# Five butterfly levels moved from GpSimd to VectorE, stage one's up picks packed into 26 steps, and both ends reordered

**Trace summary.** The page is one execution under the profiler, slowest core; times in us unless marked ns, Lnnn a source line. Parts: engine busy times, 40 slices in busy tenths (PEclk is TensorE's granted clock), DMA queues, the critical chain, the costliest instruction groups (busy, mean ns, idle before and its releaser), DMA issues.

```text
span 413.7 us, 8569 instructions; the slowest of 8 cores (408.1 to 413.7 us)
## 1 busy us (share of the span) xinstructions
PE 378.4 (91%) x2173; PEld 341.6 (83%) x2173; DVE 344.7 (83%) x843; ACT 225.7 (55%) x573; POOL 229.1 (55%) x242
## 2 busy tenths in 40 slices
PE   6798988999799999899879989999999999889995
PEld 6797978999699778677656989999998997668774
DVE  3679997877666999999976689988776798999996
ACT  2323476686476466556432313778785765546560
POOL 2766553889975878788411100023425258776971
PEclk9899989999899999999999999999999999999999
DMA  7506782775745555455460122636674552454442
GB/s 183 165 1 182 242 246 60 215 238 151 210 142 173 145 158 152 151 172 185 128 204 0 54 102 79 230 120 211 206 215 126 168 164 78 129 158 133 148 135 101
DMA packets 30064, 62.67 MB, mean 151 GB/s; under 512 B 9682, under 2 KB 10322, under 8 KB 30016
## 3 DMA queue, kind: packets, MB, share of 16 engines
q1 hardware_dynamic: 20512, 54.05, 41.5%
q0 software_dynamic: 9504, 8.08, 7.5%
HBM read 79.21 MB, written 9.44 MB: 214 GB/s over the span
## 4 chain that ended last, share of the span: by engine, by line
DVE 28%; PE 26%; issue 21%; ACT 14%; DMA 5%; POOL 4%; DVEq 1%; ACTq 1%; POOLq 0%; SPq 0%
PE B L1031 16%; ACT w L531 6%; DVE rows L861 5%; DVE B L877 5%; DMA raw<-weights 5%; ACT hot L569 4%; PE O L1079 4%; DVE w L907 3%; DVE hid L884 2%; POOL w L411 2%; PE O L1031 2%; DVE i L744 1%; PE O L1166 1%; ACT hval L576 1%; DVE v L735 1%
## 5 line engine op out<-in xcount | busy, mean ns | idle before, releaser
L1031 PE MATMUL O<-w,hs 128*128 128x512 f32 x576 | 135.1, 392 | 8.6 <-DVE hs L890 6.4
L1031 PE MATMUL B<-xT,w 128*128 128x384 f32 x768 | 140.5, 339 | 0.0
L1031 PEld LDWEIGHTS O<-w,hs 128*128 128x128 f32 x576 | 106.9, 188 | 35.5 <-issue 13.7
L1031 PEld LDWEIGHTS B<-xT,w 128*128 128x128 f32 x768 | 133.2, 190 | 0.0
L432 POOL DMA_INDIRECT rows<-experts,idx x64 | 73.9, 1155 | 75.2 <-DVE s L771 37.4
L531 ACT CAST w<-raw 128x512 fp32r<-128x512 f32 x128 | 78.7, 618 | 23.4 <-DMA raw<-weights 20.2
L907 DVE TENSOR_TENSOR w<-raw,w 128x512 fp32r<-128x512 f32 x60 | 64.2, 1070 | 6.0 <-ACT w L531 5.5
L418 POOL TENSOR_TENSOR hs<-hid,hs 128x384 fp32r<-128x384 f32 x56 | 59.1, 1062 | 16.0 <-ACT hs L608 14.1
L411 POOL TENSOR_TENSOR w<-raw,w 128x512 fp32r<-128x512 f32 x36 | 47.3, 1323 | 34.0 <-ACT w L531 33.3
L1079 PE MATMUL O<-hot 128*128 128x128 f32 x384 | 49.6, 285 | 8.2 <-ACT hot L569 8.2
L1079 PEld LDWEIGHTS O<-hot 128*128 128x128 f32 x384 | 47.9, 199 | 10.3 <-issue 10.3
(11 more groups left out here) (100 smaller groups left out, 387.9 us busy)
## 6 DMA issues: line engine op xcount, KB each, us to landing
raw<-weights SPq DMA_DIRECT2D x64, 512.0 KB
lows<-w SPq DMA_DIRECT2D x16, 512.0 KB, 5.7
w<-lows SPq DMA_DIRECT2D x16, 512.0 KB
xres<-x SPq DMA_DIRECT2D x4, 256.0 KB, 5.6
hid<-query_weights SPq DMA_DIRECT2D x2, 512.0 KB, 7.3
rows<-last_expert POOLq DMA_DIRECT2D x2, 512.0 KB
rows<-experts,idx POOLq DMA_INDIRECT x64
y<-xres SPq DMA_DIRECT2D x4, 256.0 KB, 2.1
```

The source lines that it names most:

```text
L1031: ins = pe.matmul(out, lhs(a), rhs(b), start=first and k == 0, stop=last and k == 2)
```

**Old kernel.**

| what | value |
|---|---|
| median of 3 runs | 416.46 us (416.06 to 417.02) |
| the profiled execution | 415.53 us |
| its span on the slowest core | 413.7 us (cores 408.1 to 413.7) |
| TensorE matmul busy | 378.4 us (91%) |
| VectorE busy | 344.7 us (83%) |
| GpSimd, ScalarE busy | 229.1 us, 225.7 us (55% each) |
| stage one: down matmuls, up matmuls | from 35.55 us, from 134.74 us |
| stage two: down matmuls, up matmuls | from 248.69 us, from 338.73 us |
| the cast of the first half of the query weights, ScalarE | 1.06 us |
| a pick: project, add, VectorE means | 673 ns, 744 ns |
| low part of a weight block, VectorE mean | 1070 ns |

**Task.**

```python
x = x + 0.5 * ffn(layernorm(x))      # stage one
x = x + attn(layernorm(x))           # the state branch
x = x + 0.5 * ffn(layernorm(x))      # stage two, same weights

def ffn(x):                          # B 8, T 512, D 512; H 4, K 8, DK 64; E 4096, NK 128
    q = (x @ Wq).reshape(b, t, H, 2, DK)
    s1, i1 = top_k(q1 @ keys1, K); s2, i2 = top_k(q2 @ keys2, K)
    final_scores, pk_idx = top_k(s1[..., :, None] + s2[..., None, :], K)
    final_indices = i1 * NK + i2     # at pk_idx
    hidden = silu(x . e_down[final_indices]) * relu(final_scores)
    return sum(hidden * e_up[final_indices])

def attn(u):
    state = u @ W_b_rank @ W_b_state
    state = apply_butterfly(state, A_factors)    # 6 levels of 2x2 factors over 64 states
    return state @ W_c_rank @ W_c_model + D_vec * u
```

**Change tried.** GpSimd keeps the first butterfly level; VectorE makes the other five, one in each of batches 8 to 12, after that batch's one-hots. Stage one's remaining 23 picks are spread over 26 up steps instead of 29; stage two keeps 29. ScalarE builds the diagonal at up step 26 instead of after the up loop, casts two of stage two's first weight blocks between the branch's tiles instead of in the last up steps, and casts the first query weights in two halves, each followed by VectorE's low part of that half. One remainder moves ahead of one set of statistics in the branch.

```diff
 TAIL = 2
+LATE = 4
+DIAG_AT = 26
 NTMP = 5
...
 DOWN_PICKS = [picks + AHEAD for picks in EARLY_PICKS]
-UP_SPAN = 29
+UP_SPAN = (26, 29)
 DVE_ITEMS = list(range(AHEAD_AT + NW, ITEMS))
...
     counts = list(PICKS_IN[s]) + [1] * AHEAD
-    counts += [sum(j * UP_SPAN // left == u for j in range(left)) for u in range(STEPS)]
+    counts += [sum(j * UP_SPAN[s] // left == u for j in range(left)) for u in range(STEPS)]
     assert sum(counts) == PICKS
...
         qk_low = sem("qk_low")
+        first_high = sem("first_high")
         first_low = sem("first_low")
...
         HEAD_LEVELS = 1
-        FLY_AT = [9 + 3 * lvl for lvl in range(LEVELS - HEAD_LEVELS)]
+        FLY_AT = [BATCHES - LEVELS + HEAD_LEVELS + lvl for lvl in range(LEVELS - HEAD_LEVELS)]
         MATRIX_AT = [4, 11, 18]
...
-                pool.wait_ge(qk_high, j + 1)
+                pool.wait_ge(qk_high, j)
                 if j < 2:
...
                     gathers(s, i)
-                    if s == 0 and i in FLY_AT:
-                        butterfly(HEAD_LEVELS + FLY_AT.index(i))
                     if i >= AHEAD_AT and i - AHEAD_AT not in DVE_HIDDEN:
...
                 act.copy(w[:, n % NW, H, :], raw[:, p % NR, n % 2, :]).then_inc(w_high, 1)
+            def first_weights_high(h):
+                act.wait_ge(qk_in[0], 16)
+                cols = slice(h * P, h * P + P)
+                act.copy(wq[:, H, 0, :, cols], wq_raw[:, 0, :, cols]).then_inc(first_high, 1)
...
+            def diagonal():
+                act.wait_ge(att_in, 16 * 5)
+                for block in range(SPARE_BLOCKS - DVE_STEP, SPARE_BLOCKS):
+                    act.wait_ge(*hidden_low_done(0, block))
+                for c in range(KC):
+                    ins = act.activation(diag[:, c, :], ident[:], ACT.Copy, scale=dcol[:, c:c + 1])
+                ins.then_inc(diag_done, 1)
             x_rounded(0, 0)
-            query_weights_high(0)
+            first_weights_high(0)
             x_rounded(0, 1)
+            first_weights_high(1)
             query_weights_high(1)
...
                         state_matrix(MATRIX_AT.index(u - 1 - NH + LEAD))
-                    if u < STEPS - TAIL and (n := s * ITEMS + STEPS + u + NW) < STAGES * ITEMS:
+                    if s == 0 and u == DIAG_AT:
+                        diagonal()
+                    if u < STEPS - LATE and (n := s * ITEMS + STEPS + u + NW) < STAGES * ITEMS:
                         weights_high(n)
...
-                act.wait_ge(att_in, 16 * 5)
-                for block in range(SPARE_BLOCKS - DVE_STEP, SPARE_BLOCKS):
-                    act.wait_ge(*hidden_low_done(0, block))
-                for c in range(KC):
-                    ins = act.activation(diag[:, c, :], ident[:], ACT.Copy, scale=dcol[:, c:c + 1])
-                ins.then_inc(diag_done, 1)
                 for t in range(NT - 1):
...
                     branch_z(t)
+                    if t == 0:
+                        for i in range(NW - LATE, NW - TAIL):
+                            weights_high((s + 1) * ITEMS + i)
                 branch_x(NT - 1)
...
-            def query_weights_low():
-                dve.wait_ge(qk_high, 1)
-                parts = wq[:, :, 0, :, :]
-                dve.tensor_tensor(parts[:, L, :, :], wq_raw[:, 0, :, :], parts[:, H, :, :].bitcast(F32), ALU.subtract).then_inc(first_low, 1)
+            def first_weights_low(h):
+                dve.wait_ge(first_high, h + 1)
+                cols = slice(h * P, h * P + P)
+                dve.tensor_tensor(wq[:, L, 0, :, cols], wq_raw[:, 0, :, cols], wq[:, H, 0, :, cols].bitcast(F32),
+                                  ALU.subtract).then_inc(first_low, 1)
...
+            def butterfly(lvl):
+                src, dst = (fw[:, 0, :], fw[:, 2, :]) if lvl % 2 == 0 else (fw[:, 2, :], fw[:, 0, :])
+                halves = [v.rearrange("r (a i b) -> r a i b", a=2 ** lvl, i=2) for v in (src, dst, fw[:, 3, :])]
+                dve.wait_ge(fly, 2 * lvl)
+                for i in range(2):
+                    for j in range(2):
+                        at = lvl * 4 + 2 * i + j
+                        ins = dve.tensor_scalar(halves[1 + i][:, :, j, :], halves[0][:, :, i, :], fac[:, at:at + 1], None, ALU.mult)
+                ins.then_inc(fly, 1)
+                dve.wait_ge(fly, 2 * lvl + 1)
+                dve.tensor_tensor(dst, dst, fw[:, 3, :], ALU.add).then_inc(fly, 1)
             def project(s, k):
...
             x_remainder(0, 0)
-            query_weights_low()
+            first_weights_low(0)
             x_remainder(0, 1)
+            first_weights_low(1)
             statistics_in(2)
...
                     one_hots(s, *divmod(n, NB))
+                    if s == 0 and n in FLY_AT:
+                        butterfly(HEAD_LEVELS + FLY_AT.index(n))
                     for k in picks_in(s, n - 1):
...
                 x_remainder(1, 0)
+                x_remainder(1, 1)
                 statistics(1, "ffn", 2)
-                x_remainder(1, 1)
                 branch_sum(3)
...
                 pe.wait_ge(x_low, s * NT + 2 * pair + 2)
-                if s == 0:
-                    pe.wait_ge(qk_low, 1) if h2 else pe.wait_ge(first_low, 1)
+                if s == 0 and h2:
+                    pe.wait_ge(qk_low, 1)
                 for h in heads:
+                    if s == 0 and h2 == 0:
+                        pe.wait_ge(first_low, h + 1)
                     for c in range(KC):
```

**After the run.** Run time went down by 1.4%.

The changed kernel took 410.84 us (median of 4 runs, 409.67 to 411.69), the kernel before 416.66 us (416.06 to 417.02): a ratio of 0.9863, with a 95% interval from 0.9835 to 0.9891. In some executions, whatever the kernel, the cores of a die run at a lower granted clock and take some per cent longer; the ratios leave those out. The profiled execution took 411.69 us, with core spans from 405.4 to 409.7 us (before: 408.1 to 413.7 us).

What follows compares the result with a forecast made beforehand. TensorE was taken to bound stage one's down steps where not held up, VectorE the up steps; -3.3 + 2 - 4 - 0.8 - 0.4 = -6.5 us at most, 5 us likeliest: 411.5 us, 80% between 407.8 and 415.0 us.

Steps and rivals of the forecast that it cites:

- a new wait that was not named: Whole kernel: a new wait usually takes part of the 6.5 us gain, so 5 us was put as likeliest.
- The end of stage one: Last up steps and tile 0's normalised rows: packed picks let TensorE's waits shrink by 4 us of the 4.8.
- VectorE's bound in the up: Stage one's up steps: about two more picks by step 22 stand ahead of VectorE's low parts, costing 2 us.
- The feared 7 us: Stage one's up: butterflies and earlier picks delay low parts by 7 us, kernel 418 us; slower by over 0.2%: chance 0.10.
- The down: Stage one's down steps: without five butterfly levels GpSimd keeps up and TensorE's 2.83 us idle goes, giving 3.3 us.
- five short levels: Stage one's down: VectorE, 60 to 70% busy in those slices, should have room for the five butterfly levels.
- The moved remainder: End of stage one: the remainder moved ahead of the statistics takes about 0.8 us of a 1.02 us wait.
- The start: Start of the kernel: half a cast of 1.06 us leaves the chain, giving 0.4 us.

**Why the prediction was right in its sum and wrong in some of its steps.**

The kernel was forecast at 411.5 us, 5 us less, and took 410.84 us, 5.8 us less. But one large term of the sum, 3.3 us for stage one's down, gave next to nothing, and on the median core a change of the clock that the sum did not have made up for half of it. So that the total came out so near is in part luck. The sum's terms came to 6.5 us, and 1.5 us were taken off for a new wait that was not named; a new wait did come, in the down, and took most of that term.

- **The main cause** is the packing of stage one's 23 picks into 26 up steps. With the picks over 29 steps again and all else of the change in place, the kernel took 416.66 us, a ratio to before of 1.0008; with the packing alone the ratio was 0.9942 (0.9891 to 0.9993), 2.4 of the 5.8 us. The packing lets the last pick's sum and tile 0's normalisation finish under the last up steps, and ScalarE's reordering keeps the branch that now starts early from waiting for casts and diagonal: with that undone the kernel took 413.14 us.
- **The end of stage one:** TensorE's two waits there, 4.8 us together, one in the last up steps and one ahead of tile 0's transposes, were to shrink by 4 us. On core 0 the waits of 1.77 and 3.06 us became one of 0.54 us, 4.3 us back, and every core gained as much: right in mechanism and nearly in size.
- **VectorE's bound in the up:** 2 us were charged, as the earlier picks delay VectorE's low parts. TensorE's waits for low parts inside the up grew on core 0 from 1.3 us (0.39 + 0.19 + 0.17 + 0.57) to 3.1 us (0.48 + 0.39 + 0.61 + 0.57 + 1.06), 1.8 us. By the medians over the cores they grew from 2.0 to 3.1 us, and on two cores they shrank: the cost is there, at about half the charge. Net, the up fell from 74.8 to 72.4 us (median core). The feared 7 us, with the butterflies pushing the up's low parts back too, did not come: on core 0 VectorE had done its last level by 121 us, and the up began at 132 us.
- **The down** was to give 3.3 us, as VectorE, 60 to 70% busy, should have room for "five short levels". This step failed: the down stayed at 98.2 us. GpSimd's levels did cause the old wait of 2.8 to 3.0 us, as forecast, and with no levels on any engine the down took 93.6 us. (GpSimd's five levels measured 9.2 us on the slowest core, not 10.5 us, which is five times one of the longer ones.) But VectorE's levels were not short: on core 0 the 25 operations took 11.2 us together (10.0 + 1.2), where undisturbed ones of 0.66 + 0.22 us a level would make 4.4 us. A level's products took 3.27 us while GpSimd multiplied gates and made a low part, and a pick's projection 2.75 us instead of 0.68 us. From 98 to 113 us on core 0, VectorE's busy time rose from 9.6 to 14.5 of 15 us, and its gated values came so late that ScalarE waited 5.1 us for them. With the five levels back on GpSimd the kernel took 409.92 us, a ratio of 0.9849 (0.9779 to 0.9919), so moving them gained nothing that the times show. The traces of all the kernels leave it 0.2 to 1.3 us: the stretch from the seventh batch's gate matmuls to the first up matmul took 44.0 to 44.7 us with the levels on GpSimd, 43.4 to 43.9 us with them on VectorE and 40.7 us without them. A share of busy time taken over 10 us is no room: what counts is whether the engine has time just ahead of the wait that ends last, beside the engine that runs at the same time.
- The Trainium skill, "SBUF — State Buffer", section "Who interferes with whom", says that VectorE and GpSimd share a pair of SBUF ports under an exclusive lock, which can hold up a VectorE operation in a two-port mode, or one with two SBUF inputs beside a GpSimd instruction that reads SBUF, while GpSimd's runs. This case's trace agrees in the durations, 0.66 us with GpSimd idle and 3.27 us with it busy; that the lock is the mechanism was not isolated by a run here.
- **The clock** was left out of the forecast. The 3.06 us wait before the branch was followed on six of eight cores by a granted clock of 0.50 to 0.79 in the stretch of 208 to 213 us, and the branch took 19.3 to 20.6 us there, against 17.8 us on the two cores at 1.00, which had waited as long. With the wait cut to about 0.5 us all cores stayed at 1.00, and the median branch fell from 19.4 to 17.7 us. On the median core this 1.7 us stood in for half of what the down did not give. The slowest core of the profiled execution before was one of those two, so the clock is no part of what the slowest core gained there.
- **The moved remainder**, one remainder of a tile made ahead of a set of statistics in the branch, was put at 0.8 us and gave 0.1 us (TensorE's wait for it was 1.02 us before, 0.92 us after). VectorE's statistics were not all that lay ahead of it: with them out of the way VectorE is idle for 0.99 us, most of it until ScalarE's cast of the tile ends, which waits for TensorE's own transposes. In the two kernels whose VectorE makes no levels (back on GpSimd, or left out) TensorE's wait was 0.56 us: on core 0 VectorE began about 0.1 us after the cast's end there, and 0.45 us after it in the changed kernel. What holds it for that time is not shown.
- **The start**, where the cast of the first query weights was split in two, was put at 0.4 us. The first down matmul came at 34.1 to 34.5 us (median core) in the five traced kernels with the split cast, and at 34.8 to 35.5 us in the three without: about 0.7 us. Stage two's down, which the forecast did not have, took 89.7 to 89.8 us in the same five kernels and 90.0 to 90.1 us in the three; the cause is not shown.

**What to carry to other kernels.**

Before moving work to an engine that looks less busy, look at the waits in the few microseconds around the new place, and price the operation as it runs beside its neighbour: here the same four products took 0.66 or 3.27 us. When several engines share a loop and a serial tail follows it, spread the side work so that its last piece ends some steps before the loop does, and then look at what the earlier start runs into: here casts that waited for a load, worth about another 2 us by the medians. A wait ahead of a chain of short matmuls may cost more than its length: here the clock fell after it on six of eight cores.

**What the runs showed of the hardware.**

- VectorE's operations stretched here over more than one GpSimd instruction: in the changed kernel a projection begun at 107.24 us took 2.75 us, while GpSimd ran two instructions of 1.31 and 0.74 us back to back, where the same operation took 0.68 us in the kernel without the levels. In the kernel before, too, a projection beside GpSimd's butterfly and low part took 2.05 us. Single products of a level, 0.23 us at the median, took up to 2.07 us on core 0.
- A single idle stretch of 3.06 us on TensorE was followed by the half clock level on core 1, a granted clock of 0.50 over the next 5 us; core 5, after a wait as long, stayed at 1.00. With the picks over 29 steps the wait was 4.2 us on every core, all eight fell below 1.00, and the median branch took 20.1 us instead of 17.7 us.
